# Differential attention: outputs in two banks by halves of the heads, weighting, square and product from PSUM, residual two steps later

### What does this kernel compute?

```
q1, q2, k1, k2: 16 heads x 93 x 8;  v: 16 heads x 93 x 16
lam  = exp(sum(lambda_q1 * lambda_k1)) - exp(sum(lambda_q2 * lambda_k2)) + LAMBDA_INIT
y    = softmax(mask(q1 k1^T / sqrt(8))) v - lam * softmax(mask(q2 k2^T / sqrt(8))) v
y    = y / sqrt(mean(y * y over the 16 features) + 1e-5) * gamma * (1 - LAMBDA_INIT)
h    = h + y w_proj
```

### What does the change do?

The outputs of heads 0 to 7, both maps, go to bank 0 and those of heads 8 to 15 to bank 1, so a bank is complete after two passes, and TensorE waits for each bank by itself. VectorE works by halves: reciprocal of 16 denominators, the first maps weighted into SBUF, the second maps weighted and multiplied by minus lambda in one instruction in place in PSUM, their sum in PSUM. ScalarE squares out of PSUM (scaled by 1/sqrt(16)), VectorE sums 17 columns of which the last holds the 1e-5, GpSimd takes the power of 8 columns instead of 16, twice per utterance, and VectorE multiplies out of PSUM. The residual is added two utterances behind in place of one, and GpSimd cuts after the odd passes. The other three attentions only drop an index and a list.

```diff
     def position(self, w, j):
 
         n = 4 * w + j
-        return (n, 0) if self.banks_o == 1 else (n // 2, n % 2)
+        return n % HEADS, n // HEADS
...
-    dve.sem_inc(a.outputs_read, 3 - a.banks_o)
+    dve.sem_inc(a.outputs_read, 2)
...
     def utterance(b, buf, first, cutting):
         for p in range(a.pairs):
+            if roots is not None and not first and p % 2 == 0:
+                roots(b - 1, p // 2)
             shift(b + 1, 1 - buf, p)
-            if p == 1 and root is not None and not first:
-                root(b - 1)
-            if cutting and p % (a.pairs // DC) == 0:
+            if cutting and (p + 1) % (a.pairs // DC) == 0:
...
     def weigh(b, buf, p):
-        if p == 0:
-            pe.wait_ge(a.outputs_read, b + 1)
+        if p % (HEADS // 8) == 0:
+            pe.wait_ge(a.outputs_read, a.banks_o * b + (p * 8 // HEADS + 1))
         pe.wait_ge(a.probs_ready, a.pairs * b + (p + 2))
...
             if p and not last:
                 exponential(b + 1, 1 - buf, p - 1)
+            if square is not None and p == 1 and not first:
+                square(b - 1, 1)
+            if square is not None and p == 3:
+                square(b, 0)
...
+def differential_dve(dve, a, context, mean_square, normalise, add, shared):
+
+
+    def utterance(b, buf, age, last):
+        for p in range(a.pairs):
+            half = p // 2
+            if age >= 1 and p == 1:
+                context(b - 1, 1)
+            if p == 3:
+                context(b, 0)
+            if age >= 2 and p == 2:
+                add(b - 2)
+                measure_dve(dve, shared, b - 2, a.added, b - 1)
+            if age >= 1 and p % 2 == 0:
+                mean_square(b - 1, half)
+            if not last:
+                evacuate_dve(dve, a, b + 1, 1 - buf, p)
+            if age >= 1 and p % 2 == 0:
+                normalise(b - 1, 1 - buf, half)
+
+    for p in range(a.pairs):
+        evacuate_dve(dve, a, 0, 0, p)
+    utterance(0, 0, 0, False)
+    utterance(1, 1, 1, False)
+    with dve.Fori(0, B // 2 - 2) as i:
+        for j in range(2):
+            utterance(2 * i + j + 2, j, 2, False)
+    utterance(B - 2, 0, 2, False)
+    utterance(B - 1, 1, 2, True)
+    mean_square(B - 1, 0)
+    normalise(B - 1, 1, 0)
+    context(B - 1, 1)
+    add(B - 2)
+    measure_dve(dve, shared, B - 2, a.added, B - 1)
+    mean_square(B - 1, 1)
+    normalise(B - 1, 1, 1)
+    add(B - 1)
+    measure_dve(dve, shared, B - 1, a.added, B)
...
-        diff = s.sb("diff", [P, 2, D])
-        square = s.sb("square", [P, 3, HEADS])
-        w_loaded, lam_summed, lam_exp, gamma_ready, ms_ready, rms_ready = (
-            s.sem(k) for k in ("w_loaded", "lam_summed", "lam_exp", "gamma_ready", "ms_ready", "rms_ready"))
+        first = s.sb("first", [P, P])
+        square = s.sb("square", [P, HEADS // 2, HD + 1])
+        root = s.sb("root", [P, 2, HEADS // 2])
+        w_loaded, lam_summed, lam_exp, gamma_ready, inverted, weighted, differed, squared, ms_ready, rms_ready = (
+            s.sem(k) for k in ("w_loaded", "lam_summed", "lam_exp", "gamma_ready", "inverted", "weighted", "differed",
+                               "squared", "ms_ready", "rms_ready"))
         sent_clear = s.sem("sent_clear")
         LOADS = 9 + P // HD
+
+        def outputs_of(half):
+            of = a.ps_o[0:T, half, 0:HEADS * (HD + 1)].rearrange("p (h m e) -> p m h e", h=HEADS // 2, m=2)
+            return of[:, 0, :, 0:HD], of[:, 1, :, 0:HD], a.ps_o[0:T, half, 0:HEADS * (HD + 1)].rearrange(
+                "p (n e) -> p n e", n=HEADS)[:, :, HD]
+
...
-                def root(b):
-                    pool.wait_ge(ms_ready, b + 1)
-                    pool.tensor_tensor(square[0:T, 2, :], square[0:T, 1, :], minus_half[0:T, 0:HEADS],
+                def roots(b, half):
+                    pool.wait_ge(ms_ready, 2 * b + (half + 1))
+                    pool.tensor_tensor(root[0:T, 1, :], root[0:T, 0, :], minus_half[0:T, 0:HEADS // 2],
                                        ALU.pow).then_inc(rms_ready, 1)
 
-                attention_pool(pool, a, root)
+                attention_pool(pool, a, roots)
...
+                def square_of(b, half):
+                    act.wait_ge(differed, 2 * b + (half + 1))
+                    act.wait_ge(ms_ready, 2 * b + half)
+                    act.activation(square[0:T, :, 0:HD], outputs_of(half)[1], ACT.Square,
+                                   scale=1.0 / math.sqrt(HD)).then_inc(squared, 1)
+
+                attention_act(act, a, ctx_scale=gamma[:, 1:2], square=square_of)
...
+                steps.link(dve.memset(square[0:T, :, HD:HD + 1], EPS))
...
-                steps = GroupSteps(dve, a.step, 5, 6)
-                d0, d1 = (diff[0:T, k, :].rearrange("p (h e) -> p h e", h=HEADS) for k in range(2))
-                wide = lambda x: x.unsqueeze(2).broadcast_to([T, HEADS, HD])
-
-                def context(b, buf):
-                    first, second = (a.ps_o[0:T, k, 0:HEADS * (HD + 1)].rearrange("p (h e) -> p h e", h=HEADS)
-                                     for k in range(2))
-                    dve.reciprocal(a.rden[0:T, 0, :], first[:, :, HD])
-                    steps.link(dve.reciprocal(a.rden[0:T, 1, :], second[:, :, HD]))
-                    steps.link(dve.tensor_scalar(a.rden[0:T, 1, :], a.rden[0:T, 1, :], minus_lambda, None, ALU.mult))
-                    dve.tensor_tensor(d0, first[:, :, 0:HD], wide(a.rden[0:T, 0, :]), ALU.mult)
-                    dve.tensor_tensor(d1, second[:, :, 0:HD], wide(a.rden[0:T, 1, :]), ALU.mult).then_inc(a.outputs_read, 1)
-
-                def difference(b, buf):
-                    dve.wait_ge(a.outputs_read, b + 2)
-                    steps.link(dve.tensor_tensor(d0, d0, d1, ALU.add))
-                    steps.link(dve.tensor_tensor(d1, d0, d0, ALU.mult))
-                    steps.link(dve.tensor_reduce(square[0:T, 0, :], d1, AX.X, ALU.add))
-                    steps.link(dve.tensor_scalar(square[0:T, 1, :], square[0:T, 0, :], 1.0 / HD, EPS, ALU.mult, ALU.add))
-                    dve.sem_inc(ms_ready, 1)
-
-                contexts = (context, difference)
-
-                def finish(b, buf):
-                    dve.wait_ge(rms_ready, b + 1)
-                    dve.tensor_tensor(a.ctx[0:T, buf, :].rearrange("p (h e) -> p h e", h=HEADS), d0,
-                                      wide(square[0:T, 2, :]), ALU.mult).then_inc(a.ctx_ready, 1)
+                rden = a.rden[0:T, :].rearrange("p (h m) -> p m h", m=2)
+                wide = lambda x: x.unsqueeze(2).broadcast_to([T, HEADS // 2, HD])
+
+                def context(b, half):
+                    n = 2 * b + (half + 1)
+                    first_out, second_out, sums = outputs_of(half)
+                    dve.wait_ge(a.weighed, 2 + a.pairs * b + (2 * half + 2))
+                    dve.reciprocal(a.rden[0:T, :], sums).then_inc(inverted, 1)
+                    dve.wait_ge(inverted, n)
+                    dve.tensor_tensor(first[0:T, :].rearrange("p (h e) -> p h e", h=HEADS // 2), first_out, wide(rden[:, 0, :]),
+                                      ALU.mult).then_inc(weighted, 1)
+                    dve.scalar_tensor_tensor(second_out, second_out, minus_lambda, wide(rden[:, 1, :]), ALU.mult,
+                                             ALU.mult).then_inc(weighted, 1)
+                    dve.wait_ge(weighted, 2 * n)
+                    dve.tensor_tensor(second_out, second_out, first[0:T, :].rearrange("p (h e) -> p h e", h=HEADS // 2),
+                                      ALU.add).then_inc(differed, 1)
+
+                def mean_square(b, half):
+                    dve.wait_ge(squared, 2 * b + (half + 1))
+                    dve.tensor_reduce(root[0:T, 0, :], square[0:T, :, :], AX.X, ALU.add).then_inc(ms_ready, 1)
+
+                def normalise(b, buf, half):
+                    dve.wait_ge(rms_ready, 2 * b + (half + 1))
+                    dve.tensor_tensor(a.ctx[0:T, buf, half * P:(half + 1) * P].rearrange("p (h e) -> p h e", h=HEADS // 2),
+                                      outputs_of(half)[1], wide(root[0:T, 1, :]), ALU.mult).then_inc(a.outputs_read, 1)
+                    if half:
+                        dve.wait_ge(a.outputs_read, 2 * b + 4)
+                        dve.sem_inc(a.ctx_ready, 1)
 
                 def add(b):
                     dve.wait_ge(a.out_done, b + 1)
                     dve.tensor_tensor(hidden[0:T, b, :], a.ps_g[0:T, 0, 0:D], hidden[0:T, b, :], ALU.add).then_inc(a.added, 1)
 
                 dve.wait_ge(a.const_ready, attention_constants_ready(a))
-                attention_dve(dve, a, steps, contexts, add, finish, shared)
+                differential_dve(dve, a, context, mean_square, normalise, add, shared)
```

More of the change, by code:

```diff
@@ L381, in __init__ @@
         self.probs = s.sb("probs", [P, 2, 2, GT])
-        self.rden = s.sb("rden", [P, self.banks_o, HEADS])
+        self.rden = s.sb("rden", [P, HEADS])
         self.ctx = s.sb("ctx", [P, 2, D])
```

(63 more changed lines are left out.)

### What did one profiled run look like?

One profiled execution on the slowest core, in us unless ns is written; L12 is line 12 of the kernel. 1 busy time (PEld: TensorE's weight loads), 2 busy tenths in 40 slices (PEclk: granted clock), 3 DMA queues, 4 the chain that ended last, 5 costly groups with the idle time before them and its releaser, 6 DMA issues. The chain is left out here.

```text
span 4078.9 us, 57909 instructions
## 1 busy us (share of the span) xinstructions
PE 3154.3 (77%) x17655; PEld 2131.8 (52%) x17656; DVE 2397.4 (59%) x3739; ACT 1436.6 (35%) x2459; POOL 1547.7 (38%) x1169
## 2 busy tenths in 40 slices
PE   7589925669848999889704999578788888759999
PEld 3357713347635666666603998234343343345677
DVE  0448863248553677777552443578788888831465
ACT  2224400124302232232222443255556556403344
POOL 0117600047402555555364222056565555610221
PEclk9689957769988666676756999688888888869899
DMA  1000004620020000000152111322122122100000
GB/s 47 12 0 0 0 3 78 96 26 0 11 92 0 0 0 0 0 0 0 52 147 52 49 49 39 110 53 53 47 60 54 50 55 54 30 23 0 6 12 13
DMA packets 239758, 140.19 MB, mean 34 GB/s; under 512 B 169121, under 2 KB 212323, under 8 KB 239664
## 3 DMA queue, kind: packets, MB, share of 16 engines
q1 hardware_dynamic: 226000, 120.84, 12.4%
q0 software_dynamic: 12192, 14.43, 1.2%
q10 hardware_dynamic: 1472, 3.85, 0.3%
HBM read 103.54 MB, written 35.44 MB: 34 GB/s over the span
## 5 line engine op out<-in xcount | busy, mean ns | idle before, releaser
L2117 POOL TENSOR_TENSOR ssm_dBx<-ssm_du,ssm_bc_wide 128x1488 f32<-128x1488 f32 x128 | 427.0, 3341 | 198.3 <-DVE ssm_state L2422 197.0
L2422 DVE TENSOR_TENSOR_SCAN ssm_state<-ssm_dA,ssm_dBx 128x372 f32<-128x372 f32 x512 | 434.2, 909 | 104.9 <-ACT ssm_dA L2211 84.4
L2296 PE MATMUL ssm_y<-ssm_hC,top_ident 128*128 128x512 f32 (+1 forms) x768 | 406.2, 672 | 94.5 <-DVE ssm_hC L2427 87.3
L2211 ACT ACTIVATE ssm_dA<-ssm_delta,ssm_decay 128x368 f32<-128x368 f32 x512 | 276.6, 564 | 190.4 <-DVE ssm_state L2422 178.7
L554 PE MATMUL dattn_outputs<-dattn_v,dattn_probs 93*93 (+1 forms) x2048 | 278.0, 311 | 58.1 <-DVE dattn_diff L1463 58.1
L2296 PEld LDWEIGHTS ssm_y<-ssm_hC,top_ident 128*128 128x128 f32 x768 | 157.8, 216 | 309.4 <-issue 166.7
L554 PEld LDWEIGHTS dattn_outputs<-dattn_v,dattn_probs 93*93 93x93 f32 x2048 | 265.2, 226 | 62.9 <-issue 61.8
L492 POOL TENSOR_TENSOR dattn_soft<-dattn_soft,dattn_negmax 93x744 f32<-93x744 f32 x128 | 185.7, 1451 | 270.1 <-DVE dattn_negmax L659 270.1
L615 ACT ACTIVATE dattn_probs<-dattn_probsT 93x744 f32<-93x744 f32 x128 | 100.6, 786 | 457.5 <-PE dattn_probsT L538 457.3
L2427 DVE TENSOR_TENSOR ssm_hC<-ssm_state,ssm_c_wide 128x1488 f32<-128x1488 f32 x128 | 218.0, 1703 | 5.1
L482 POOL TENSOR_TENSOR eattn_k<-eattn_k_all,eattn_only 128x372 f32<-128x372 f32 x64 | 51.6, 807 | 373.2 <-ACT eattn_k_all L762 189.1
(11 more groups left out here) (511 smaller groups left out, 7380.0 us busy)
## 6 DMA issues: line engine op xcount, KB each, us to landing
ssm_bc_wide<-bc_rows SPq DMA_DIRECT2D x128, 372.0 KB, 4.2
route_stage<-in_L_ffn_W SPq DMA_DIRECT2D x32, 512.0 KB, 4.0
qkv_rows<-rattn_rows SPq DMA_DIRECT2D x32, 288.0 KB, 3.0
rattn_heads<-qkv_rows SPq DMA_DIRECT2D x96, 96.0 KB, 3.4
moe_sent<-top_blank SPq DMA_DIRECT2D x1, 8060.0 KB, 27.0
tiles_x_in<-moe_sent SPq DMA_DIRECT2D x31, 260.0 KB, 2.7
ssm_state<-moe_back SPq DMA_DIRECT2D x32, 160.0 KB
tok_frames<-in_frames ACTq DMA_DIRECT2D x8, 376.0 KB, 8.5
```

The source lines that it names most:

```text
L2117: pool.tensor_tensor(dBx[:, k % 2, :, :], du[:, :, :], bc_wide[:, q % BUFS, 0, k % 2, :].unsqueeze(1).broadcast_to([P, CC, GT]), ALU.mult) ...
L2211: act.activation(by_utterance(dA[:, ring(k, c), 0:GT])[:, :, 1:], by_utterance(delta[:, c, :])[:, :, 1:], ACT.Exp, scale=decay[:, c, k:k + ...
L2296: mm = pe.matmul(ps_y[:, at], ident[:, :], hC[:, k % 2, :, :].rearrange("p c t -> p (c t)")[:, at], start=(k == 0), stop=(k == N - 1), ski ...
L2422: dve.tensor_tensor_scan(state[:, k % 2, c, :], dA[:, ring(k, c), 0:GT], dBx[:, k % 2, c, :], 0.0, ALU.mult, ALU.add).then_inc(scanned, 1)
```

### What were the times without the change?

| | |
|---|---|
| profiled execution, time | 4080.59 us |
| its span | 4078.9 us |
| granted TensorE clock, mean over the span | 0.82 |
| PE busy over the span | 3154.3 us (77%) |
| DVE busy over the span | 2397.4 us (59%) |
| POOL busy over the span | 1547.7 us (38%) |
| PE idle before the weighing matmuls of this layer, until DVE's L1463 | 58.1 us |

### What was expected?

The prediction took the GpSimd and VectorE loop as limit: 8.2 us, twice per utterance 16.5, 17.3 with handoffs, about 18 with low-clock stretches. That saves 100 us: 3978 us, range 3890 to 4035.

### Did it help?

New time over old: 0.9658, so faster.

The kernel takes 3934.36 us (median of 4 runs, 3924.06 to 3944.45) against 4076.41 us before (median of 4): a ratio of 0.9658, with a 95% interval of 0.9615 to 0.9702, 142 us faster. The profiled execution took 3938.99 us, its span is 3937.3 us, and the granted clock over the whole span is 0.846 instead of 0.82.

The account below looks back on a forecast made before the run.

Parts of the forecast that it names:

- the clock makes the difference: Differential attention's weighing: TensorE sets the pace, its clock falling to 1.2 GHz; matmuls 362 ns against 246 in the gated attention.
- the idle time in the wait for the outputs: TensorE, busy 4.70 of 6.80 us at 2.4 GHz, waits for the last outputs read behind VectorE's 2.15 us scaling.
- a loop of 8.2 us per half utterance: GpSimd and VectorE alternating: shift 1.45, cut with copy 1.8, root 1.6, then normalising, context and evacuation 3.4 us.
- the figure that the prediction had for TensorE by itself: TensorE at full clock: twice the gated utterance less one projection, about 13.2 us per utterance.
- The estimates for the other engines: Work per utterance: VectorE 12 to 13 us; GpSimd 12.6 us for four shifts, two cuts and two roots.
- 18 us per utterance: Differential attention after the change: about 18 us per utterance instead of 21.1, written as 100 us saved.
- 17.3 for the loop with its handoffs: GpSimd and VectorE loop, twice per utterance: 16.5 us, about 17.3 with handoffs.
- The forecast's way to a slower kernel: TensorE's wait twice per utterance keeps the clock low: some 24 us per utterance, kernel 4175 us; chance of slower 0.04.

### Why was the prediction right, and where its size was off?

**The main cause.** VectorE no longer scales the denominators by minus lambda in an instruction of its own. In the kernel before this was an instruction on 93x16 numbers, 2150 ns in the mean, between the last weighing and the reading of the outputs; TensorE idled 58 us behind it, and its clock was 0.68 over the layer. With this instruction alone folded into the next one, in the kernel before, the time fell from 4080.9 to 3975.5 us: 105 us, where the whole change gave 142.

**The gain came mostly by the clock, and little by shorter waits.** Windows from the first weighing to the last (us, busy us and count of PE, PEld, DVE, ACT, POOL, then the clock): the kernel before, the kernel before with the scaling folded, the kernel after, and the kernel after with GpSimd's cuts behind the even passes.

```profile
1312.70:1987.00 674.30, 608.42 (x3732) 459.35 (x3731) 473.79 (x617) 201.35 (x282) 368.05 (x274) 0.68 0.00 0
1313.30:1878.60 565.30, 484.23 (x3732) 362.44 (x3730) 407.54 (x586) 204.33 (x282) 369.83 (x274) 0.86 0.00 0
1314.60:1847.20 532.60, 491.56 (x3732) 370.93 (x3730) 338.96 (x683) 216.15 (x345) 370.94 (x306) 0.84 0.00 0
1309.10:1731.60 422.50, 420.96 (x3731) 325.78 (x3730) 338.44 (x683) 208.43 (x345) 370.04 (x306) 0.96 0.00 0
```

With the fold alone TensorE idled longer than before, 565.3 - 484.2 = 81.1 us instead of 65.9. Its wait for the outputs shrank to 0.6 us, but waits for the normalised context (55.2 us, 30 times, at most 1.9) and for VectorE to read the scores (25.2 us, 29 times) came in its place. Its busy time for as many matmuls fell by 124.2 us, and the clock rose: busy time times clock is 414 us before and 416 with the fold. In the kernel after, 116.9 of the layer's 141.7 us are shorter busy time and 24.9 less idling. Only with the cuts behind the even passes is the idling nearly gone, 1.5 us. The forecast said that the clock makes the difference, which holds, and that the idle time in the wait for the outputs goes ahead of its fall, which the trace before shows. But it is not the amount of idling that sets the clock: 81.1 us of it went with a clock of 0.86, and 65.9 with 0.68. Why the low stretches are shorter with the fold, these runs do not show.

**Why so small an instruction took 2150 ns.** The prediction read the duration and did not ask. In the timeline of the kernel before, GpSimd and then VectorE:

```profile
1612.88 1.42 POOL L492 TENSOR_TENSOR dattn_soft<-dattn_soft,dattn_negmax 93x744 f32<-93x744 f32 x1 [5.51 <-DVE dattn_negmax L659]
1614.27 1.43 POOL L482 TENSOR_TENSOR dattn_k<-dattn_k_all,dattn_only 128x744 f32<-128x744 f32 x1
```

```profile
1613.32 2.42 DVE L1461 TENSOR_SCALAR dattn_rden<-dattn_rden,dattn_lam_s 93x16 f32<-93x16 f32 x1
```

It starts at 1613.32, inside the shift, and ends at 1615.74, 0.04 us after the cut (1614.27 + 1.43 = 1615.70). Its shortest execution is 229 ns, and another scaling of the same shape in the same layer takes 171 ns. In 28 of its 32 executions it ends 0.03 us after a cut; in the last two, with neither shift nor cut beside them, it takes 0.23 us. So it did not compute for 2 us; it was held while GpSimd worked. A VectorE instruction with two tensors as inputs was held as well: with the second maps' outputs moved from PSUM to SBUF, and nothing else changed, the normalising grew from 285 to 1195 ns and the kernel from 3934.4 to 3995.7 us. The Trainium skill, "SBUF — State Buffer", section "Who interferes with whom", says that VectorE shares one of its two SBUF port pairs with GpSimd, that an instruction of VectorE with two SBUF inputs contends with a GpSimd instruction that reads SBUF, and that one with at most one SBUF input does not unless it runs in a two-port mode. This trace agrees: 1195 ns with both inputs in SBUF, 285 ns with one in PSUM. Under which of the two cases the scaling falls, no run here shows.

**The new limit: right.** The prediction said that no engine alone would bound the layer, but a loop of 8.2 us per half utterance: GpSimd's shift, cut and root, then VectorE's normalising, context and evacuation. The trace after shows 8.23 us from shift to shift. With only the order of the cuts put back, so that none stands between a shift and the root that VectorE waits for, the kernel took 3828.1 us, 106 less than with the whole change, and TensorE ran at a clock of 0.98 to 0.99 with 13.2 us per utterance, the figure that the prediction had for TensorE by itself. So the change itself gave away 106 us by moving the cuts, and the forecast, which had the cut in its loop, did not ask what its place cost. The estimates for the other engines were a little high: per utterance VectorE was busy 157.85 / 240 x 16.64 = 10.9 us (12 to 13 forecast) and GpSimd 172.04 / 240 x 16.64 = 11.9 us (12.6).

**The step that was mis-sized.** The prediction took 18 us per utterance: 17.3 for the loop with its handoffs and some more for stretches at the low clock. (The saving was then written as 32 x 3.2 = 100 us; 21.1 less 18 is 3.1, and 32 x 3.1 is 99.) It measured 16.64. The loop's shift-to-shift time of 8.23 us already holds the handoffs, and a stretch at 1.2 GHz costs little where the loop is the limit: from shift to shift before a cut the starts are 1605.77, 1613.90, 1624.16, 1632.39 and 1640.29 us, so the halves take 8.1, 10.3, 8.2 and 7.9 us, although TensorE ran at 1.2 GHz from 1605.8 to 1618.8. Only one half was lengthened, by about 2 us. The error of 1.4 us in 32 utterances is 44 us, the distance from the forecast 3978 us to the measured 3934; the measured time lies within the range of 3890 to 4035.

**The risk that did not come.** The forecast's way to a slower kernel was two waits per utterance that keep the clock low throughout. From 1340 to 1820 us, about 29 utterances, TensorE waited ahead of the weighing only 15 times, at most 1.1 us and 15.5 us in all, and 20 times for the normalised context ahead of turning it (20.4 us); the clock was 0.86 to 0.87.

**What was moved without effect.** VectorE's wait for the projection, 110 us of the layer before, looked like a cost that the later residual removes. With the residual put back one utterance behind, the kernel took 3940.9 us, ratio to before 0.9669 (0.9637 to 0.9701) against 0.9658 (0.9615 to 0.9702): no difference clear of the noise. From 1340 to 1740 us VectorE then waited 35.1 us for the projection, but its wait for the scores was 6.5 us instead of 40.9, while its wait for GpSimd's root stayed (76.1 us, 74.0 in the kernel after). One wait took the place of the other.

**What stays open.** The scaling folded alone gives 105 us. The whole change with the cuts left behind the even passes gives 253 (4080.9 - 3828.1), so all the rest of it is worth 147 us on top of the fold, and the moved cuts take 106 of these back (the kernel after belongs to an earlier set of runs; the two sets differ by some 5 us). How the 147 us divide between the halves, the operands in PSUM and the smaller root is not shown. With the operands in SBUF the kernel took 61 us more, but that was with the cuts moved; the halves without the fold, and the finished kernel without it, were not run.

### What carries over to other kernels?

When a tiny VectorE instruction on SBUF shows a mean ten times its minimum, look at what GpSimd runs at its start and end before anything else: fold it away, or leave an operand in PSUM. Before adding up each engine's own time, walk one round of the loop between two engines that work in order; an independent instruction between a result and the engine that waits for it (here a cut ahead of a root) cost 106 us, beside the 142 that the whole rewrite gained, and moving it away is one line. Compare TensorE's busy time and clock for the same matmuls, and not only its waits: here a kernel in which it waited longer was 105 us faster.

### What did the runs show of the hardware that was not expected?

The low clock does not last for a fixed time, nor does full work at once bring back the high one. In the kernel before TensorE was busy 15.53 of 15.6 us at a clock of 0.51; in the kernel after 13.00 of 13.00 us at 0.50. With the scaling folded away the fall behind a wait of 1.87 us, in a stretch with 6.39 of 9.20 us busy, was over in less than 4 us. Windows of that kernel:

```profile
1604.90:1614.10 9.20, 6.39 (x61) 4.89 (x60) 7.84 (x10) 3.78 (x5) 8.09 (x7) 1.00 0.00 0
1614.10:1617.90 3.80, 3.80 (x22) 3.26 (x20) 1.50 (x2) 1.85 (x3) 2.66 (x3) 0.55 0.00 0
```

So the layer's mean clock was as high there (0.87) as after the whole change, although TensorE was busy for a smaller share of the time (171.46 of 200 us against 218.74 of 240). Why the low stretch is so short there is not settled by these runs.

The hold goes by GpSimd's instruction, not by the shape of VectorE's. In the kernel with the fold, another scaling of 93x16, 170 ns in the median, took 0.84 us when a shift ran, from the timeline:

```profile
1624.56 1.65 POOL L492 TENSOR_TENSOR dattn_soft<-dattn_soft,dattn_negmax 93x744 f32<-93x744 f32 x1
...
1625.41 0.84 DVE L1470 TENSOR_SCALAR dattn_square<-dattn_square 93x16 f32<-93x16 f32 x1
```

It ends at 1626.25, 0.04 us after the shift.
